# AdaLN and FFN layer with eight experts, two per token: six of them on gathered slots instead of on all tokens

## The chip, the cores and the metric

The kernel runs on one core of one Trainium2 chip. The metric is the device time of one execution in microseconds (us). A core has a matrix engine (TensorE, in profiles PE, its weight loads PEld), VectorE (DVE), ScalarE (ACT), GpSimd (POOL) and SyncE (SP), which here only issues DMAs. The engines run their own programs and wait for each other on semaphores.

## The reference

1024 tokens of 128 features (two batches of 512). A gate gives each token a weight for each of eight experts; the two largest are kept as they are (not scaled to one) and the others are zero. Each expert is a three-layer network. Their weighted sum goes through an fp8-like matmul, and the input is added.

```python
xn = rms_w * (x * rsqrt(mean(x * x) + EPS))
gate_w = softmax(xn @ wg_W + wg_b + (genre_embed @ gg_W + gg_b))
topk_w, topk_i = top_k(gate_w, 2)
cw = sum(one_hot(topk_i, 8) * topk_w[..., None], axis=-2)
h1 = relu(einsum('bsh,ehm->bsem', x, W1) + b1)        # H=128 -> M=256
h2 = relu(einsum('bsem,emn->bsen', h1, W2) + b2)      # 256 -> 256
out_e = einsum('bsen,enh->bseh', h2, W3) + b3         # 256 -> 128
cond = einsum('bseh,bse->bsh', out_e, cw)
q = fp8_e4m3(bf16(cond) / s_in) @ fp8_e4m3(kernel / s_k) * (s_in * s_k)
out = x + (bf16(q) + bias)
```

## The kernel before

Every expert runs for every token. The work is cut into 16 units: expert u // 2 on half u % 2 of the tokens, 512 columns (the last four units are in another order, so that the two halves of the tokens end one after the other). Features lie on partitions, tokens along the free dimension.

All large matmuls work in float32r, a form of float32 that the engine takes with one stream of the columns but with fewer bits. For full accuracy each operand is split into a high part (a rounded copy) and a low part (the rest), and a product becomes three matmuls, hi·hi, lo·hi and hi·lo (`products`, L797 to L804):

```python
for wh, wl, mh, ml in parts:
    for a, b in ((wh, mh), (wl, mh), (wh, ml)):
        last = pe.matmul(bank, a, b, start=start and n == 0, stop=stop and n == passes - 1)
```

A unit has 6 such matmuls in layer 1 (two blocks of 128 outputs), 12 in layer 2 (two blocks, two blocks of inputs) and 6 in layer 3, 24 in all, each with 512 columns and 128x128 weights. `early_layer2` (L829) is layer 2 with the matmuls that need the low part put last.

Around them, per unit: ACT applies bias and ReLU from PSUM to SBUF (L433, L445, two of 128x512 each) and makes the high part of h1 (L437); DVE makes the high part of h2 (L638), both low parts (L587, L630), and mixes the result of layer 3 into the sum (`mix`, L656: (o + b3) * weight of the token, then `add`, L664). The weight of each token lies along the free dimension, and so is needed on every partition: it is transposed, stored to DRAM and read back broadcast to 128 partitions (`cw_bc`). The weights of an expert are loaded by SP into two slots, split by ACT (L425) and POOL (L339), one expert ahead.

Before this the input is transposed on TensorE (`transpose_x`, L794), the gate is computed (`gate`, L875) and the top two are chosen on DVE (L596 to L623, a chain of small instructions, each waiting for the one before it). They lie beside units 0 to 3.

The order of each engine's work is written out by hand. The middle of TensorE's program is

```python
for s in range(MIDDLE, U - 1):
    layer1(s + 1)
    layer2(s)
    if s - 1 < U - 2:
        layer3(s - 1)
```

The end: the sum is rounded to bf16 (`cond_out`), divided by the scale in two parts (`q_a` on ACT L524, `q_v` on DVE L672), rounded to fp8's grid by adding and subtracting a number of the right exponent (L675, L678, L772, L773), multiplied by the quantized kernel (L936), with a matmul that carries NaN marks (L933), turned to bf16 (L530), bias added (L779), input added (L780), stored (L318). For the first half of the tokens this lies beside the last units and partly on POOL (L406, L408, L413, L414). After the last layer 3 it is left for the second half alone, in two pieces of 256 columns (`PIECES`), which take turns on each stage.

POOL also makes constants, computes 1/rms (L348), the two parts of 1/scale (L363 to L375, small instructions that wait for each other), and prepares the kernel for its rounding (L382 to L384). It issues four small DMAs at the start (L331 to L334).

## Time and profile before

| | us |
|---|---|
| median of 3 runs | 121.78 (120.4 to 122.56) |
| the profiled execution, its own time | 120.19 |
| its span in the profile | 118.4 |
| time of it outside the span | 1.8 |

The span runs from the first to the last recorded event. Busy times are of instructions; matmuls are pipelined, so that their recorded durations overlap, and the distance from one start to the next is what one costs. "Idle before" is the wait of the engine just before a group, with the releaser. The chain of waits goes back from the last instruction to what released each step. The granted clock (PEclk) is a share of 2.4 GHz: 1.0 is 2.4 GHz and 0.5 is 1.2 GHz.

### The profile page before, as it was taken

The numbers are of one execution on the slowest core, as the hardware profiler recorded it, in microseconds if no ns is written. First come the engines' busy times: TensorE is split into PE (matmuls) and PEld (weight loads), VectorE is DVE, ScalarE is ACT, GpSimd is POOL, SyncE is SP. The second block draws the span as 40 slices with busy tenths as digits, with TensorE's granted clock in tenths as the row PEclk, the third lists the DMA queues.
The fourth block names the chain that finished last, engine by engine and source line by source line (L and its number), as shares of the span: only waits on it lengthen the run. The fifth ranks groups of instructions, "written<-read, shape, count | busy, mean of one in ns | idle before, by whom it ended". The sixth has DMA issues, their size and how long they took to land.

```text
span 118.4 us, 1432 instructions
## 1 busy us (share of the span) xinstructions
PE 102.5 (87%) x434; PEld 79.9 (67%) x434; DVE 97.0 (82%) x140; ACT 77.8 (66%) x123; POOL 46.5 (39%) x67
## 2 busy tenths in 40 slices
PE   6794999998699999999999999999999999954030
PEld 2473878875586888788887878887888887722020
DVE  1558288456699988599999999999999998899972
ACT  4347806999882835995868786868667596740730
POOL 7718850981964003145350705080512200062180
PEclk9999558999999999999999999999999999999755
DMA  3577300112849992310230041001000000000005
GB/s 123 116 215 185 101 0 0 36 61 57 316 154 271 388 397 74 116 61 6 69 108 0 0 114 63 0 0 44 6 0 0 0 0 0 0 0 0 0 3 177
DMA packets 8535, 9.65 MB, mean 82 GB/s; under 512 B 1640, under 2 KB 7120, under 8 KB 8528
## 3 DMA queue, kind: packets, MB, share of 16 engines
q1 hardware_dynamic: 8400, 9.56, 25.0%
q8 instruction: 3, 0.05, 0.2%
q14 instruction: 4, 0.03, 0.1%
q0 software_dynamic: 128, 0.00, 0.1%
HBM read 9.01 MB, written 0.56 MB: 81 GB/s over the span
## 4 chain that ended last, share of the span: by engine, by line
PE 78%; DVE 10%; ACT 4%; issue 3%; POOL 1%; DVEq 0%; ACTq 0%
PE z L802 48%; PE o_ps L802 17%; PE z L839 2%; PE z L787 2%; PE z L840 2%; PE z L845 2%; DVE x_tok L780 1%; DVE weighted L656 1%; POOL w_lo L339 1%; PE misc L794 1%; ACT h_hi L456 1%; ACT x_hi L462 1%; ACT h L457 1%; DVE total L748 1%; DVE q_v L672 1%
## 5 line engine op out<-in xcount | busy, mean ns | idle before, releaser
L339 POOL TENSOR_TENSOR w_lo<-w_raw,w_hi 128x256 fp32r<-128x256 f32 (+1 forms) x23 | 28.8, 1267 | 51.3 <-ACT w_hi L425 51.3
L433 ACT ACTIVATE h<-z,bias_all 128x512 f32<-128x512 f32 x32 | 20.9, 688 | 11.7 <-PE z L802 11.7
L587 DVE TENSOR_TENSOR h_lo<-h,h_hi 128x1024 fp32r<-128x1024 f32 x16 | 19.9, 1244 | 4.3 <-ACT h_hi L437 4.2
L445 ACT ACTIVATE h<-z,bias_all 128x512 f32<-128x512 f32 x28 | 18.6, 679 | 7.3 <-PE z L802 4.5
L630 DVE TENSOR_TENSOR h_lo<-h,h_hi 128x1024 fp32r<-128x1024 f32 x14 | 20.5, 1464 | 2.4 <-ACT h_hi L471 2.0
L802 PE MATMUL z<-h_lo,w_hi 128*128 128x512 f32 x56 | 22.3, 397 | 0.0
L802 PE MATMUL z<-h_hi,w_lo 128*128 128x512 f32 x56 | 22.2, 396 | 0.0
L802 PE MATMUL z<-h_hi,w_hi 128*128 128x512 f32 x56 | 22.1, 395 | 0.0
L437 ACT ACTIVATE h_hi<-h 128x1024 fp32r<-128x1024 f32 x16 | 17.0, 1062 | 0.5
L638 DVE CAST h_hi<-h 128x1024 fp32r<-128x1024 f32 x12 | 15.3, 1276 | 1.7 <-ACT h L445 1.5
L802 PE MATMUL o_ps<-h_hi,w_hi 128*128 128x512 f32 x32 | 13.2, 412 | 1.5 <-DVE h_lo L646 1.4
L425 ACT ACTIVATE w_hi<-w_raw 128x256 fp32r<-128x256 f32 (+1 forms) x24 | 10.9, 480 | 4.3 <-DMA w_raw<-in_L_cond_W_dram 4.3
L802 PE MATMUL z<-x_hi,w_hi 128*128 128x512 f32 x30 | 12.0, 400 | 1.4 <-POOL w_lo L339 1.4
L802 PE MATMUL o_ps<-h_lo,w_hi 128*128 128x512 f32 x32 | 12.7, 396 | 0.0
L802 PE MATMUL o_ps<-h_hi,w_lo 128*128 128x512 f32 x32 | 12.6, 394 | 0.0
L802 PEld LDWEIGHTS z<-h_hi,w_lo 128*128 128x128 f32 x56 | 10.6, 189 | 2.5
L802 PEld LDWEIGHTS z<-h_hi,w_hi 128*128 128x128 f32 x56 | 10.5, 188 | 2.5
L802 PEld LDWEIGHTS z<-h_lo,w_hi 128*128 128x128 f32 x56 | 10.5, 188 | 2.5
L802 PE MATMUL z<-x_hi,w_lo 128*128 128x512 f32 x30 | 12.0, 399 | 0.0
L802 PE MATMUL z<-x_lo,w_hi 128*128 128x512 f32 x30 | 11.9, 398 | 0.0
L656 DVE SCALAR_TENSOR_TENSOR weighted<-o_ps,bias_all,cw_bc 128x512 f32<-128x512 f32 x13 | 9.6, 742 | 0.5 <-PE o_ps L802 0.5
L802 PEld LDWEIGHTS o_ps<-h_hi,w_hi 128*128 128x128 f32 x32 | 6.0, 187 | 4.3 <-DVE h_lo L646 1.6
(139 smaller groups left out, 140.8 us busy)
## 6 DMA issues: line engine op xcount, KB each, us to landing
cw_bc<-cw_by_expert SPq DMA_DIRECT2D x8, 512.0 KB, 6.4
w_raw<-in_L_cond_W_dram SPq DMA_DIRECT2D x16, 128.0 KB, 2.3
w_raw<-in_L_cond_W_dram SPq DMA_DIRECT2D x8, 256.0 KB, 2.9
x_tok<-in_x_dram SPq DMA_DIRECT2D x2, 256.0 KB, 3.0
out_dram<-x_tok SPq DMA_DIRECT2D x1, 256.0 KB, 2.0
out_dram<-x_tok SPq DMA_DIRECT2D x2, 128.0 KB, 2.0
bias_rows<-in_L_cond_b_dram SPq DMA_DIRECT2D x2, 8.0 KB
k_raw<-in_L_ffn_kernel_dram SPq DMA_DIRECT2D x1, 32.0 KB, 3.0
```

Source lines behind the costliest of these rows:

```text
L339: pool.tensor_tensor(w_lo[l][:, slot, :, :], w_raw[l][:, slot, :, :], w_hi[l][:, slot, :, :].bitcast(F32), ALU.subtract).then_inc(w_lo_rea ...
L425: act.activation(w_hi[l][:, slot, :, :], w_raw[l][:, slot, :, :], ACT.Copy).then_inc(w_hi_ready[l], 1)
L433: act.activation(h1[:, slot, m, :], z1[m][:, :], ACT.Relu, bias=bias_cols[:, 0, expert, m:m + 1])\
L437: act.activation(h1_hi[:, slot, :, :], h1[:, slot, :, :], ACT.Copy).then_inc(h1_hi_ready, 1)
L445: act.activation(h2[:, slot, m, :], z2[m][:, :], ACT.Relu, bias=bias_cols[:, 1, expert, m:m + 1])\
L587: dve.tensor_tensor(h1_lo[:, slot, :, :], h1[:, slot, :, :], h1_hi[:, slot, :, :].bitcast(F32), ALU.subtract).then_inc(h1_lo_ready, 1)
L630: dve.tensor_tensor(h2_lo[:, slot, :, :], h2[:, slot, :, :], h2_hi[:, slot, :, :].bitcast(F32), ALU.subtract)\
L638: dve.tensor_copy(h2_hi[:, slot, :, :], h2[:, slot, :, :]).then_inc(h2_hi_ready, 1)
L656: dve.scalar_tensor_tensor(into, o_ps[slot][:, :], b3_cols[:, expert:expert + 1], cw_bc[:, expert, half * N:(half + 1) * N], ALU.add, ALU. ...
L787: pe.matmul(z1[1][:, :], warm[:, 0:P], warm[:, :], start=True, stop=True)
L802: last = pe.matmul(bank, a, b, start=start and n == 0, stop=stop and n == passes - 1)
L839: pe.matmul(z2[m][:, :], w_hi[1][:, w_slot, k, cols], h1_hi[:, slot, k, :], start=k == 0, stop=False)
```

## The change

Two experts (`DENSE = 2`, experts 0 and 1) stay as they were: units 0 to 3, split float32r matmuls, all tokens. The other six run on slots. Each token has up to two places among them, one for each of its choices. The slots of each expert are filled up to whole tiles of 256 (`TILE`); 13 tiles (`NT`) are enough for every choice of the tokens, and all 13 are always run, with 26 blocks of 128 slots (`NBLK`).

Placement. DVE marks the members of each expert, TensorE sums them up by ten small matmuls with triangles and ones, DVE turns the counts into the number of tiles of each expert, the slot of each choice, and one-hot tables; TensorE inverts these tables by 16 small matmuls (`table`), and 16 more give each slot its weight (`cw_table`). The results are `from_row` and `to_row` (26 columns of row numbers) and `expert_of` (13 numbers).

Per tile: SP and ACT read the expert's number into a register (`value_load`). SP loads W1, W2, W3 of that expert into one of four slots (`SLOTS`). POOL gathers two blocks of 128 rows of x by indirect DMA. TensorE transposes them, DVE copies them to SBUF. The three layers are 2, 4 and 2 plain float32 matmuls of 256 columns, with bias and ReLU on ACT. TensorE transposes the result back, DVE multiplies by the slot's weight, and POOL scatters two blocks of rows to DRAM by indirect DMA, to row `k * 1024 + token`. SP has cleared these 2048 rows before. After the last scatter SP reads both rows of each token back, DVE adds them, TensorE transposes, and the end of the kernel follows for all tokens, now in four pieces of 256 columns, on DVE and ACT alone.

ACT's reading of the expert's number stands at the head of `sparse_relu1`. The diff, cut to its core; in the order SP, POOL, ACT, DVE, TensorE:

```diff
+TOP_K = 2
+DENSE = 2
+TILE = 256
+SLOTS = 4
-    U = 2 * E
+    U = 2 * DENSE
+    NT = (TOP_K * TOKENS + (TILE - 1) * SE) // TILE
+            def load_tile_weights(j):
+                expert = sp.value_load(expert_of[0:1, j:j + 1], min_val=0, max_val=SE - 1)
+                wait(sp, os_ps, j - SLOTS + 1)
+                for l, W in enumerate((W1, W2, W3)):
+                    sp.dma_start(ws[l][:, j % SLOTS, :, :],
                                 W[bass.ds(expert + DENSE, 1), :, :].rearrange("e (k p) n -> p (e k) n", p=P))
...
+            sp.wait_ge(scattered, 16 * NBLK)
+            for h in range(2):
+                sp.dma_start(back[:, h, :, :].rearrange("p k (t h) -> p k t h", h=H), rows[:, :, h * HT:(h + 1) * HT, :])\
                    .then_inc(back_loaded[h], 16)
...
+            pool.memset(zero_rows[:, :], 0.0).then_inc(zero_rows_ready, 1)
+            pool.wait_ge(from_row_ready, 1)
+            for j in range(NT):
+                for b in range(j * BPT, (j + 1) * BPT):
+                    pool.indirect_dma_start(out=xg[:, b, :], out_offset=None, in_=x_rows,
+                                            in_offset=bass.IndirectOffsetOnAxis(ap=from_row[:, b:b + 1], axis=0))\
                        .then_inc(gathered[j], 16)
...
+            pool.wait_ge(rows_cleared, 16)
+            pool.wait_ge(to_row_ready, 1)
+            for j in range(NT):
+                pool.wait_ge(o_slots_ready, j + 1)
+                for b in range(j * BPT, (j + 1) * BPT):
+                    pool.indirect_dma_start(out=sparse_out[:, :], out_offset=bass.IndirectOffsetOnAxis(ap=to_row[:, b:b + 1], axis=0),
+                                            in_=o_slots[:, b, :], in_offset=None)
...
+            for s in range(NT + 2):
+                if s < NT:
+                    sparse_relu1(s)
+                if 0 <= s - 1 < NT:
+                    sparse_relu2(s - 1)
+                if 0 <= s - 2 < NT:
+                    sparse_output(s - 2)
...
+            def sparse_x(j):
+                dve.wait_ge(xsT_ps, j + 1)
+                dve.tensor_copy(xsT[:, j % 2, :], misc[0][:, 0:TILE]).then_inc(xsT_ready, 1)
+            def sparse_store(j):
+                dve.wait_ge(osT_ps, j + 1)
+                dve.tensor_tensor(o_slots[:, j * BPT:(j + 1) * BPT, :], misc[1][:, 0:TILE].rearrange("p (b h) -> p b h", h=H),
+                                  cw_slot[:, j * BPT:(j + 1) * BPT].unsqueeze(2).to_broadcast([P, BPT, H]), ALU.mult)\
+                    .then_inc(o_slots_ready, 1)
+            for j in range(4, NT):
+                sparse_store(j - 4)
+                sparse_x(j)
...
-            for s in range(MIDDLE, U - 1):
-                layer1(s + 1)
-                layer2(s)
-                if s - 1 < U - 2:
-                    layer3(s - 1)
+            def sparse_layer1(j):
+                for m in range(MT):
+                    pe.matmul(z1[j % 2][:, m * TILE:(m + 1) * TILE], ws[0][:, j % SLOTS, 0, m * P:(m + 1) * P],
+                              xsT[:, j % 2, :], start=True, stop=True).then_inc(zs1_ready, 1)
+            sparse_transpose(0)
+            for s in range(NT + 3):
+                if s < NT:
+                    sparse_layer1(s)
+                if s + 1 < NT:
+                    sparse_transpose(s + 1)
+                if 0 <= s - 1 < NT:
+                    sparse_layer2(s - 1)
+                if 0 <= s - 2 < NT:
+                    sparse_layer3(s - 2)
+                if 0 <= s - 3 < NT:
+                    sparse_back(s - 3)
```

Three places in the order of the instructions, with their waits. The first is TensorE in the middle of its program. Before, one step of 24 matmuls; here its layers 2 and 3 (`z2` is the bank of layer 2, `o_ps` that of layer 3):

```order
222 L802 MATMUL z2_0<-h1_hi,w2_hi 128x512 [waits h2_ready,h1_lo_ready,w2_lo_ready]
223 L802 MATMUL z2_0<-h1_hi,w2_lo 128x512
224 L802 MATMUL z2_0<-h1_lo,w2_hi 128x512
228 L802 MATMUL z2_1<-h1_hi,w2_hi 128x512 [waits h2_ready]
234 L802 MATMUL o_ps1<-h2_hi,w3_hi 128x512 [waits mixed,h2_lo_ready]
240 L802 MATMUL z1_0<-x_hi,w1_hi 128x512 [waits h1_ready,w1_lo_ready]
```

Now, the step s = 3 and the start of the step s = 4:

```order
158 L1045 MATMUL z1_1<-xsT,ws1 128x256 [waits hs1_ready,xsT_ready,h1_ready,ws1_loaded3]
159 L1045 MATMUL z1_1<-xsT,ws1 128x256
160 L1035 MATMUL misc0<-ident,xg 128x128 [waits xsT_ready,gathered4]
161 L1035 MATMUL misc0<-ident,xg 128x128
162 L1056 MATMUL z2_0<-hs1,ws2 128x256 [waits hs2_ready,hs1_ready,h2_ready,ws2_loaded2]
163 L1056 MATMUL z2_0<-hs1,ws2 128x256 x3
164 L1068 MATMUL o_ps1<-hs2,ws3 128x256 [waits hs2_ready,mixed,ws3_loaded1]
165 L1068 MATMUL o_ps1<-hs2,ws3 128x256
166 L1077 MATMUL misc1<-ident,o_sb 128x128 [waits o_sb_ready]
167 L1077 MATMUL misc1<-ident,o_sb 128x128
168 L1045 MATMUL z1_0<-xsT,ws1 128x256 [waits hs1_ready,xsT_ready,h1_ready,ws1_loaded0]
```

A step has 8 matmuls of 256 columns and 4 transposes where it had 24 matmuls of 512; layer 1 of the next tile waits for `xsT`, the transposed input that DVE copies.

The second place is DVE in the same stretch. Before:

```order
60 L587 TENSOR_TENSOR h1_lo<-h1,h1_hi 128x1024 [waits h1_hi_ready]
61 L638 CAST h2_hi<-h2 128x1024 [waits l3_done,h2_ready]
62 L630 TENSOR_TENSOR h2_lo<-h2,h2_hi 128x1024 [waits h2_hi_ready]
63 L656 SCALAR_TENSOR_TENSOR weighted<-o_ps0,bias_all,cw_bc 128x512 [waits summed,cw_bc_loaded2,l3_done]
64 L664 TENSOR_TENSOR total<-total,weighted 128x512 [waits summed,mixed]
```

Now (`xg<-misc1` is `sparse_store`, `xsT<-misc0` is `sparse_x`):

```order
81 L772 COPY xsT<-misc0 128x256 [waits zs1_ready,xsT_ps]
82 L777 TENSOR_TENSOR xg<-misc1,cw_slot 128x256 [waits osT_ps]
83 L772 COPY xsT<-misc0 128x256 [waits zs1_ready,xsT_ps]
84 L777 TENSOR_TENSOR xg<-misc1,cw_slot 128x256 [waits osT_ps]
85 L772 COPY xsT<-misc0 128x256 [waits zs1_ready,xsT_ps]
```

Row 82 stores tile 0 and stands ahead of row 83, the copy of tile 4's input; in the same way each copy from tile 4 on stands behind the store of the tile four before it.

The third place is POOL. In the stretch where it split weights (L339), it now has:

```order
34 L425 MEMSET zero_rows 128x2048
35 L430 DMA xg<-in_x_dram,from_row 128x128 [waits from_row_ready]
36 L430 DMA xg<-in_x_dram,from_row 128x128 x25
37 L444 CAST s_hi<-scales 128x2 [waits warm_ready,inv_ready]
54 L462 TENSOR_TENSOR k_v<-k_v,k_a 128x128 [waits pool_chain]
55 L469 DMA sparse_out<-xg,to_row 5376x128 [waits o_slots_ready,to_row_ready,rows_cleared]
56 L469 DMA sparse_out<-xg,to_row 5376x128
57 L469 DMA sparse_out<-xg,to_row 5376x128 [waits o_slots_ready]
```

All 26 gathers stand first, then the 18 instructions of the scales and the kernel (rows 37 to 54), then the 26 scatters, two by two.

## Rows read from the trace of the kernel before

**Rows 1.** Page: span, and busy time of each engine.

```profile
span 118.4 us, 1432 instructions
PE 102.5 (87%) x434; PEld 79.9 (67%) x434; DVE 97.0 (82%) x140; ACT 77.8 (66%) x123; POOL 46.5 (39%) x67
```

**Rows 2.** Chain of waits in order of time: start, us, what.

```profile
7.11 0.45 PE misc L794 x4
...
60.59 4.19 PE z L802 x18
64.78 1.40 PE o_ps L802 x6
...
106.19 0.75 DVE weighted L656
...
115.63 0.42 DVE x_tok L780
```

**Rows 3.** Stretches: busy us (instructions) of PE, PEld, DVE, ACT, POOL; PEclk, DMA share, GB/s.

```profile
14.00:18.50 4.50, 4.50 (x12) 3.63 (x13) 3.74 (x13) 0.95 (x2) 2.07 (x10) 0.50 0.07 20
60.00:100.00 40.00, 40.00 (x173) 32.32 (x172) 39.04 (x42) 29.89 (x46) 11.74 (x9) 1.00 0.07 19
108.00:118.40 10.40, 1.19 (x9) 0.76 (x8) 6.85 (x18) 3.20 (x7) 3.14 (x2) 0.64 0.14 51
```

**Rows 4.** Timeline, first 20 us: start, us, engine, line, out<-in, idle before.

```profile
10.54 0.38 PE L897 MATMUL o_ps<-genre_rhs,genre_lhs 34*128 34x8 f32 x2 [1.83 <-DVE genre_lhs L580]
10.98 1.23 DVE L587 TENSOR_TENSOR h_lo<-h,h_hi 128x1024 fp32r<-128x1024 f32 x1 [0.49 <-ACT h_hi L437]
18.34 0.22 DVE L608 TENSOR_TENSOR ties<-rest,second 128x64 f32<-128x64 f32 x1
18.59 0.23 DVE L609 TENSOR_TENSOR ties<-ties,order 128x64 f32<-128x64 f32 x1
```

**Rows 5.** Groups by shape: line, engine, operation, count, busy us, mean ns, idle before.

```profile
L445 ACT ACTIVATE h<-z,bias_all 128x512 f32<-128x512 f32 x28 | 18.6, 679 | 7.3 <-PE z L802 4.5 <-PE z L845 2.9
L437 ACT ACTIVATE h_hi<-h 128x1024 fp32r<-128x1024 f32 x16 | 17.0, 1062 | 0.5
L530 ACT ACTIVATE y_bf<-z,s_both 128x256 bf16<-128x256 f32 x2 | 0.9, 474 | 1.4 <-PE z L936 1.4
L557 DVE TENSOR_TENSOR x_sq<-x_tok 128x512 f32<-128x512 f32 x1 | 0.7, 691 | 2.1 <-DMA x_tok<-in_x_dram 2.1
L672 DVE SCALAR_TENSOR_TENSOR q_v<-cond_out,inv_hi,q_a 128x256 f32<-128x256 bf16 x2 | 0.9, 484 | 0.2 <-ACT q_a L524 0.2
L766 DVE TENSOR_TENSOR cond_out<-q_a,total 128x256 bf16<-128x256 f32 x2 | 0.7, 416 | 0.0
L675 DVE TENSOR_SCALAR q_m<-q_v 128x256 int32<-128x256 int32 x2 | 0.5, 284 | 0.0
L669 DVE COPY cw_rows<-misc 64x128 f32<-64x128 f32 x1 | 0.3, 275 | 0.0
L383 POOL TENSOR_SCALAR k_v<-k_raw,inv_hi 128x128 f32<-128x128 bf16 x1 | 1.5, 1489 | 0.1
```

**Rows 6.** Timeline of POOL: its DMA issues, first and last of the scales' instructions.

```profile
2.01 0.80 POOL L331 DMA_DIRECT2D condT<-in_cond_dram  x1
2.81 0.53 POOL L332 DMA_DIRECT2D genre_rhs<-in_L_cond_gg_W_dram  x1
...
12.78 0.18 POOL L363 CAST s_hi<-scales 128x2 fp32r<-128x2 f32 x1
...
16.44 0.26 POOL L375 TENSOR_TENSOR s_both<-scales 128x1 f32<-128x1 f32 x1
```

**Rows 7.** DMA issues: out<-in, count, KB each, us from issue to landing; POOL's queue's packets.

```profile
q0 software_dynamic: 128, 0.00, 0.1%
...
x_tok<-in_x_dram SPq DMA_DIRECT2D x2, 256.0 KB, 3.0
...
genre_rhs<-in_L_cond_gg_W_dram POOLq DMA_DIRECT2D x1, 1.0 KB, 2.6
```

More of the change, by code:

```diff
@@ L534, in _ @@
+            act.wait_ge(scales_ready, 2)
+            low_quotient(0)
+            low_quotient(1)
+            nan_marks(0)
+            nan_marks(1)
+            low_quotient(2)
+            low_quotient(3)
+            to_bf16(0)
+            to_bf16(1)
+            nan_marks(2)
+            nan_marks(3)
+            to_bf16(2)
+            to_bf16(3)
+        @program.vector
         def _(dve):
@@ L783, in _ @@
+            finish(0)
+            for stage in (piece_up, piece_down):
+                stage(2)
+                stage(3)
+            for n in range(1, len(PIECES)):
+                finish(n)
+        @program.tensor
         def _(pe):
@@ new lines, in _ @@
+            pe.matmul(misc[0][:, 0:(T + 1) * SE], ones[:, :], offset[:, :], start=True, stop=False)
+            pe.wait_ge(member_ready, 1)
+            pe.matmul(places, tri[:, :], member[:, :, :].rearrange("p t e -> p (t e)"), start=False, stop=False)
+            for t in range(T):
+                later = T - t
+                last = pe.matmul(misc[0][:, (t + 1) * SE:(T + 1) * SE].rearrange("p (t e) -> p t e", e=SE), ones[:, :],
+                                 member[:, t:t + 1, :].to_broadcast([P, later, SE]), start=False, stop=t == T - 1)
@@ L916, in _ @@
-            for s in range(MIDDLE, U - 1):
-                layer1(s + 1)
-                layer2(s)
-                if s - 1 < U - 2:
-                    layer3(s - 1)
-            layer2(U - 1)
-            late_layer3(U - 2)
-            late_layer3(U - 1)
+            pe.wait_ge(code_block_ready, 1)
+            for c in range(4):
+                pe.wait_ge(in_column_ready, c + 1)
+                for n in range(c * TK // 4, (c + 1) * TK // 4):
+                    last = pe.matmul(table, in_column[:, n, :], code_block[:, n, :], start=n == 0, stop=n == TK - 1)
@@ new lines, in _ @@
+            last.then_inc(table_ps, 1)
+            layer3(1)
+            layer2(3)
+            pe.wait_ge(from_row_ready, 1)
+            pe.wait_ge(cw_block_ready, 1)
+            for n in range(TK):
+                last = pe.matmul(cw_table, in_column[:, n, :], cw_block[:, n, :, :].rearrange("p v b -> p (v b)"),
+                                 start=n == 0, stop=n == TK - 1)
+            last.then_inc(cw_table_ps, 1)
+            pe.wait_ge(cwT_ready, 1)
+            layer3(2)
+            pe.wait_ge(mixed, 1)
@@ new lines, in sparse_layer2 @@
+            def sparse_layer2(j):
+                pe.wait_ge(ws_loaded[1][j % SLOTS], 16 * (j // SLOTS + 1))
+                pe.wait_ge(h2_ready, 2 * U)
+                wait(pe, hs2_ready, (j - 1) * MT)
+                pe.wait_ge(hs1_ready, (j + 1) * MT)
+                for m in range(MT):
+                    for k in range(MT):
+                        last = pe.matmul(z2[j % 2][:, m * TILE:(m + 1) * TILE],
+                                         ws[1][:, j % SLOTS, k, m * P:(m + 1) * P],
+                                         hs1[:, j % 2, k, :], start=k == 0, stop=k == MT - 1)
+                    last.then_inc(zs2_ready, 1)
@@ new lines, in sparse_layer3 @@
+            def sparse_layer3(j):
+                pe.wait_ge(ws_loaded[2][j % SLOTS], 16 * (j // SLOTS + 1))
+                pe.wait_ge(mixed, U)
+                wait(pe, o_sb_ready, j - 1)
+                pe.wait_ge(hs2_ready, (j + 1) * MT)
+                for k in range(MT):
+                    last = pe.matmul(o_ps[j % 2][:, 0:TILE], ws[2][:, j % SLOTS, k, :],
+                                     hs2[:, j % 2, k, :], start=k == 0, stop=k == MT - 1)
+                last.then_inc(os_ps, 1)
```

804 lines of the change are left out of this document (443 added, 361 removed).

## The prediction

> **What bounds the kernel now.** I read the page first. TensorE is busy for 102.5 of 118.4 us [rows 1]. The table by stretches says that from 60 to 100 us it is busy in every microsecond at clock 1.00, while DVE, at 39.0 of 40, is nearly as full [rows 3]. The chain of waits then gives the price of a unit: 18 matmuls of layers 1 and 2 in 4.19 us and 6 of layer 3 in 1.40, so 5.6 us for 24 matmuls of 512 columns, 0.233 us each [rows 2]. DVE is second only because of this: it follows TensorE's beat. Twelve units become sparse, 12 x 5.6 = 67 us of this. That is all that the change can take from. Ahead of the units and behind them the chain goes through small steps: from the last layer 3 (its mix starts at 106.19) to the last addition (ends at 116.05) [rows 2], then 2.35 us for the store of the output, to 118.4.
>
> **Matmuls of the sparse tiles.** A tile has 8 plain float32 matmuls of 256 columns. The only plain float32 matmul in the trace is L897: the program issues one, the trace has two records [rows 4]. It has 8 columns, so its price per column is not shown. From below, two records that each stream once: 2 x 0.233 / 2 = 0.233 us for 256 columns. The kernel before computes a float32 product as three of the four products of halves; all four, two in each record, would be 4 x 0.117 = 0.467 us, my upper end at this clock. I take 0.467, since three products is the nearest row and a plain product cannot leave out more than the split one does. So 8 x 0.467 = 3.73 us, and 4 transposes at 0.45 / 4 = 0.11 [rows 2]: 4.2 us a tile, 54.6 for 13. At the lower end 2.3 a tile, 30 in all. The Trainium skill ("FP8 and Floating Point Precision", TensorE Precision Notes) says that true float32 takes 4 passes through the array. By that the sum is the one that I take; the two records of rows 4 agree with it and don't prove it.
>
> Against 67 us the change thus saves only 12.5 us of matmul time: 13 x 256 slots are 54% of 6 x 1024 tokens, but each column costs 4 streams in place of 3, and the transposes come on top.
>
> **A wait inside each step.** The order of DVE (rows 82 and 83 of its order above) has the store of tile j - 4 ahead of the copy of tile j's input. The store waits for the transposes that TensorE does last in step j - 1, and TensorE can't begin step j, layer 1 of tile j, without the copy. The transposes to that copy were ready long before. So from step 4 on TensorE stands still for one store, 0.42 (L766, 256 columns), one copy of 256 columns, 0.35 (0.275 for 128 in L669), and about 0.25 for the drain and two semaphores: 1.0 us [rows 5]. Nine steps: 9 us. Below it is zero, if the matmul queue hides it; above 1.5 each. I take 1.0: nothing else stands ready in TensorE's program. ACT has 5 instructions of 0.47 (L530) a step [rows 5] and a register load; that fits beside 5.2 us as long as the load is under 2.5. SP's loads of 512 KB a tile have a full step and land in about 3 us [rows 7].
>
> **Before the first tile.** Everything below is needed before layer 1 of tile 0, and little of it lies beside matmuls of use. DVE is free at 12.2 (the low part of h1, 10.98 + 1.23); 16 small instructions at 0.25 (18.34 to 18.59) give the members at 16.2 [rows 4]. TensorE has by then begun layer 2 of unit 0, at 13.5, at half clock as before (0.50 from 14 to 18.5) [rows 3]: 12 x 0.43 = 5.1, then layer 1, 1.4, then ten small ones, 1: at 21. DVE's chain to the tables: 8 small, 2.0, two of 416 elements, 1.2, four of 512 at 0.69 (L557), 2.8 [rows 5]: 27. A copy and the low part of h2, 1.5: 28.6, for which layer 3 of unit 0 has waited since 25. Then 1.4 + 2.8 of matmuls and 16 small ones, 2: 34.8, and DVE gives `from_row` at 35.5. Five more small ones, a low part (1.2): 37.9. Layers 3 and 2: 42.1. ACT's two ReLUs and one copy of unit 3, 2 x 0.68 + 1.06 = 2.4 [rows 5], a low part, 1.2, layer 3, 1.4, transposes and a copy, 0.7: **48 us**. From below 43, if the clock stays high and the waits are shorter; from above 54, if SP, POOL and the one-hot tables come late. In the kernel before, four units' work at this place ends about 8 us sooner, by the units that are left (12 x 5.6 back from 107 is 40).
>
> **The end of the tiles.** 48 + 54.6 + 9 + 1 (the last step waits for ACT) = 112.6, store at 113.2.
>
> **POOL.** Its plain DMAs take 0.53 us, and 0.80 with 64 elements [rows 6]; POOL's queue has 128 packets in all [rows 7]. An indirect one of 128 rows is not shown. With 0.27 more for 64, 128 rows give 0.53 + 0.54 = 1.07 us. From below 0.53. From above I allow 2.0, since the index has to be read too. At 1.07: gathers from 35.5 to 63, 18 instructions of the scales and the kernel, 3.9 us (12.78 to 16.70) [rows 6] and 3.6 for the three on the kernel, the longest of which took 1.5 (L383) [rows 5]: 71. The first store is ready at about 65, so POOL catches up at 2.1 a tile against 5.2, and only the last pair of scatters counts: 2.1 us. Price c at which it decides: 35.5 + 7.5 + 52 c = 115.3, c = 1.39.
>
> **The way through DRAM,** all on the path. Scatters to 115.3, landing 2.1 after the issue (2.6 less 0.53) [rows 6, 7]: 117.4. Two reads of 512 KB: 256 KB took 3.0 [rows 7], so 3.3 and, one behind the other, 4.7: 122.1.
>
> **The end.** Two sums of 512, 0.69 each, the second after its read: 122.8. On DVE, in order: for the first half 2 x 0.42, ACT's part 0.5, 2 x 0.48, 4 x 0.28, 4 x 0.42 [rows 5]: 127.4; for the second half the same up to the rounding, 3.4; then one finish (0.8), the rounding, 1.7, the other three finishes, 2.4 and ACT between, 0.5: 136. Store 2.35: a span of **138**. Before, this end took 12.2 us from mix to the span's end, since half the tokens were done beside the last units and POOL took part; now it is 16.
>
> **The sum.** 138 + 1.8 outside the span is 139.8, against 120.19 of the profiled execution. The median of before is 1.3% above that execution: 139.8 x 1.013 = 141.6. I say **141 us**. By parts: start +8, matmuls -12.5, waits in the steps +10, scatters and reads +9, end +4.
>
> **Rivals.**
> 1. POOL decides. An indirect DMA of 1.6 us: 35.5 + 7.5 + 83.2 = 126.2 in place of 115.3, so 152; at 2.0 it is 173. For it: 52 issues on one engine that has had four. Against: the rows give 1.07. Beside it a page: the Trainium skill ("SBUF — State Buffer", Who interferes with whom) says that POOL's making of descriptors is held up while DVE runs a copy in its two-port mode. Here most of DVE's copies in the tiles read PSUM, and no row shows such a hold-up. Chance 0.2.
> 2. The wait in the steps is hidden or half as long: 132 to 136. For it: the drain and semaphores are my estimate. Against: the last transposes of a step stand directly ahead of layer 1 of the next, with nothing between. Chance 0.15.
> 3. The clock falls in the tiles. Before, it fell to 0.50 after a stretch of small matmuls and waits, and to 0.64 behind 108 [rows 3]. At half clock 54.6 becomes 109 and the time 195; for a third of the tiles, 159. Against: 80% busy steps. Chance 0.08.
> 4. The other side, faster: a plain float32 matmul streams only twice. The tiles then take 30 + 10 and would end 24.6 us sooner. POOL must follow: with c below 0.9 it does, and the time is 141 - 24.6 = 116. At c = 1.07 POOL's 98.6 takes the place of 90.7, and the time is 124. It decides from 0.33 us for 256 columns downward. Against: three products before were all needed. Chance 0.06, half of it with such a c and so faster.
> 5. The change doesn't run fewer slots than it says: no, the 13 tiles are fixed in the program.
>
> **How the numbers follow.** My forecast, 137 to 147, has 0.51. Rivals 1 and 3 reach up, 2 and 4 down. The range of 8 in 10: 129 to 158, which holds the start's 43 to 54, c up to 1.7 and steps without a wait. A measurement tells about 2% from no change. Faster by over 2% (under 119.3): 0.03 from rival 4 and 0.01 for what I don't see; within 2%: 0.04, between rivals 4 and 2; slower: 0.92.
>
> **What would show it.** In the profile after: a plain 256-column matmul's pairs start 0.47 apart; the idle of TensorE before layer 1 of a tile is ended by DVE's `xsT`, nine times, 1 us; L430 and L469 last about 1.1 us each and POOL idles between scatters; the first L1045 starts near 48; the reads L362 are issued near 117, and DVE bounds the last 16 us. I am wrong if the pairs are 0.23 apart, if POOL is busy to the last scatter, or if the tiles' PEclk is under 0.9.

## The result, and the profile after

| | before | after |
|---|---|---|
| median, us | 121.09 (120.23 to 122.56, 4 runs) | 141.03 (140.43 to 141.35, 4 runs) |
| profiled execution, us | 120.19 | 140.91 |
| its span, us | 118.4 | 139.2 |

The ratio is 1.167, 95% interval 1.156 to 1.178: slower by a sixth. The forecast was 141. Some executions of a kernel are some per cent slower than its others (of `e7_end` 133.07 and 133.43, of `e11_warm` 129.75 and 129.96, of the kernel before up to 122.75), and the ratios leave those out, while the medians here and below have them in.

The page of the kernel after: the span, busy time, the granted clock in 40 slices, shares of the chain, and groups (busy us, mean ns | idle time before, and what ended it).

```profile
span 139.2 us, 1775 instructions
PE 96.0 (69%) x456; PEld 75.8 (54%) x456; DVE 57.2 (41%) x147; ACT 56.1 (40%) x111; POOL 71.3 (51%) x110
PEclk9999999658959999999999999999999998555555
PE 51%; DVE 25%; DMA 7%; issue 6%; ACT 4%; POOL 3%; POOLq 1%; SPq 1%; DVEq 0%; ACTq 0%
...
L469 POOL DMA_INDIRECT sparse_out<-xg,to_row x26 | 25.0, 962 | 18.7 <-DVE xg L777 12.9
L430 POOL DMA_INDIRECT xg<-in_x_dram,from_row x26 | 25.3, 974 | 18.0 <-DVE from_row L743 10.4
...
L1045 PE MATMUL z<-xsT,ws 128*128 128x256 f32 x52 | 14.2, 395 | 9.7 <-DVE xsT L772 9.7
```

TensorE was the bound before, busy for 102.5 of 118.4 us [rows 1]. It is now busy for 96.0 of 139.2, and no engine is near full. Its busy time fell by 6.5 us and the span grew by 20.8, so TensorE stands still for 27.3 us more than before. The 6.5 are a difference too: from 50 to 119 us, which holds the tiles, it is busy for 53.4 us, where from 40 to 107 us before, which holds the twelve units, it was busy for 65.6; the stretches ahead of these and behind them take 5.6 more than before. The stretches say where the idle time is.

The table by stretches of the kernel after (columns as in [rows 3]):

```profile
27.00:38.00 11.00, 8.21 (x34) 6.81 (x34) 3.64 (x10) 2.32 (x3) 1.20 (x2) 0.77 0.58 194
38.00:49.00 11.00, 10.62 (x46) 8.54 (x47) 6.84 (x12) 2.32 (x3) 8.56 (x9) 0.84 0.85 239
...
64.00:104.00 40.00, 32.56 (x159) 26.80 (x157) 6.04 (x16) 16.98 (x40) 24.28 (x40) 1.00 0.49 139
...
119.00:139.20 20.20, 4.58 (x24) 2.97 (x24) 11.47 (x34) 4.87 (x12) 0.00 (x0) 0.50 0.25 82
```

In the tiles (64 to 104) TensorE is busy for 81%, where 60 to 100 us had 100% [rows 3]; DVE has gone from 39 of 40 us to 6. Behind 119 us TensorE has 4.6 us of work in 20, at 1.2 GHz (0.50).

The chain of waits of the kernel after, in order of time (start, us, what): the front up to the tables' end, one step, and the way out.

```profile
27.55 2.90 PE o_ps L917 x6
30.45 0.43 PE z L939
...
34.07 1.70 PE misc L1013 x16
35.80 0.20 DVE row_of L742
36.02 0.18 DVE from_row L743
...
63.52 1.10 PE z L1045 x4
64.62 0.22 PE misc L1035 x2
64.84 1.73 PE z L1056 x8
66.56 0.86 PE o_ps L1068 x4
67.43 0.23 PE misc L1077 x2
67.72 0.31 issue
68.03 0.42 DVE xsT L772
68.58 1.10 PE z L1045 x4
...
110.83 0.44 DVE xg L777
...
117.84 2.22 DMA sparse_out<-xg,to_row
120.07 4.04 DMA zero_rows<-sparse_out
124.20 0.70 DVE weighted L828
```

Read one step from the top. Eight records of L1056 take 1.73 us, and they are four plain matmuls of 256 columns: 0.432 us each, against my 0.467. From L1045 at 63.52 to the next at 68.58 is 5.06 us, of which 3.9 are work of TensorE (the step of `e1_copy_first` below, which has no wait). The rest, 1.17 us, is the path from its last transpose through DVE and back. DVE's timeline in the same step shows why that path is long:

```profile
67.68 0.42 DVE L777 TENSOR_TENSOR xg<-misc,cw_slot 128x256 f32<-128x256 f32 x1 [4.31 <-PE misc L1077]
68.03 0.41 DVE L772 COPY xsT<-misc 128x256 f32<-128x256 f32 x1
```

DVE slept for 4.31 us on the store's input, while the input of the copy queued behind it had been ready since 64.8.

### The profile page after: what moved, and what is told of

It reads as the page before. It is cut to its first block, busy times and chain, and to the rows that moved or that the text cites. A ratio compares the mean times of both kernels' runs of the same rounds, so it can differ in the third digit from the quotient of the medians.

```text
span 139.2 us, 1775 instructions
## 1 busy us (share of the span) xinstructions
PE 96.0 (69%) x456; PEld 75.8 (54%) x456; DVE 57.2 (41%) x147; ACT 56.1 (40%) x111; POOL 71.3 (51%) x110
## 4 chain that ended last, share of the span: by engine, by line
PE 51%; DVE 25%; DMA 7%; issue 6%; ACT 4%; POOL 3%; POOLq 1%; SPq 1%; DVEq 0%; ACTq 0%
PE z L1056 16%; PE z L1045 10%; PE o_ps L1068 7%; PE o_ps L917 5%; DVE xsT L772 3%; DMA zero_rows<-sparse_out 3%; POOL sparse_out L469 3%; DMA x_tok<-in_x_dram 3%; DVE h_lo L628 3%; DVE in_column L734 2%; PE misc L1035 2%; PE z L939 2%; PE z L940 2%; PE misc L1077 2%; DMA sparse_out<-xg,to_row 2%
## 5 line engine op out<-in xcount | busy, mean ns | idle before, releaser
L469 POOL DMA_INDIRECT sparse_out<-xg,to_row x26 | 25.0, 962 | 18.7 <-DVE xg L777 12.9
L430 POOL DMA_INDIRECT xg<-in_x_dram,from_row x26 | 25.3, 974 | 18.0 <-DVE from_row L743 10.4
L1056 PE MATMUL z<-hs,ws 128*128 128x256 f32 x104 | 24.6, 379 | 0.0
L1045 PE MATMUL z<-xsT,ws 128*128 128x256 f32 x52 | 14.2, 395 | 9.7 <-DVE xsT L772 9.7
L537 ACT ACTIVATE hs<-z,bias_all 128x256 f32<-128x256 f32 x26 | 10.9, 471 | 23.6 <-PE z L1045 23.4
L1056 PEld LDWEIGHTS z<-hs,ws 128*128 128x128 f32 x104 | 18.8, 190 | 2.1
L546 ACT ACTIVATE hs<-z,bias_all 128x256 f32<-128x256 f32 x26 | 11.0, 471 | 14.2 <-PE z L1056 14.2
L1045 PEld LDWEIGHTS z<-xsT,ws 128*128 128x128 f32 x52 | 9.0, 189 | 12.7 <-issue 12.0
L500 ACT ACTIVATE h<-z,bias_all 128x512 f32<-128x512 f32 x8 | 5.1, 685 | 17.2 <-PE z L945 17.2
L939 PE MATMUL z<-h_hi,w_hi 128*128 128x512 f32 x16 | 7.7, 481 | 1.4 <-issue 1.4
L386 POOL TENSOR_TENSOR w_lo<-w_raw,w_hi 128x256 fp32r<-128x256 f32 (+1 forms) x5 | 6.0, 1202 | 4.3 <-ACT w_hi L480 4.3
L940 PE MATMUL z<-h_hi,w_lo 128*128 128x512 f32 x16 | 7.3, 454 | 0.0
```

The lines of the kernel that those rows point to most:

```text
L430: pool.indirect_dma_start(out=xg[:, b, :], out_offset=None, in_=x_rows, in_offset=bass.IndirectOffsetOnAxis(ap=from_row[:, b:b + 1], axis=0))\
L469: pool.indirect_dma_start(out=sparse_out[:, :], out_offset=bass.IndirectOffsetOnAxis(ap=to_row[:, b:b + 1], axis=0), in_=o_slots[:, b, :], ...
L537: act.activation(hs1[:, j % 2, m, :], z1[j % 2][:, m * TILE:(m + 1) * TILE], ACT.Relu, bias=bias)\
L546: act.activation(hs2[:, j % 2, m, :], z2[j % 2][:, m * TILE:(m + 1) * TILE], ACT.Relu, bias=bias)\
L939: pe.matmul(z2[m][:, :], w_hi[1][:, expert, k, cols], h1_hi[:, slot, k, :], start=k == 0, stop=False)
L940: pe.matmul(z2[m][:, :], w_lo[1][:, expert, k, cols], h1_hi[:, slot, k, :], start=False, stop=False)
```

## The experiments

Ratios are to the kernel before, with their 95% intervals.

**1 and 2. The wait in the steps, and POOL.** `e1_copy_first` swaps two instructions of DVE (the diff below). `e2_pool_free` leaves those and moves POOL's 18 instructions on scales and kernel ahead of the gathers; the reciprocal that they need goes ahead of a low part on DVE. `e3_both` has both edits.

```diff
             for j in range(4, NT):
-                sparse_store(j - 4)
                 sparse_x(j)
+                sparse_store(j - 4)
```

> Against the changed kernel only the order of DVE in the tiles: the copy of tile j's input now stands ahead of the store of tile j - 4. Theory A (TensorE's wait for DVE in each of nine steps is on the path, and POOL's queue is the next bound right behind it): steps of 3.8 us in place of 5.07, TensorE's idle time before L1045 ended by xsT falls from 9.7 us to about 1, its last store near 102; POOL then works without a pause from its first gather at 36.5: 26 x 1.25, 5.9 for the scales, 26 x 1.26 gives 108.1 for the end of the last scatter against 118.8. Time 130 us, POOL idle for less than 1 us between the scatters. Theory B (the wait is the only bound, POOL follows in time): 9 x 1.25 = 11 us, also 130, but POOL still pauses between its pairs. Theory C (the wait is covered by something else that ends as late, such as the weights' loads): 139 to 141, and the idle time gets another releaser.

> Against the changed kernel only: the 18 instructions of the scales and of the kernel's preparation stand ahead of the gathers on POOL (it idles there for 10 us), and DVE's reciprocal that they need is earlier. Theory A: POOL catches up before tile 7 anyway, its end is set by TensorE's last tiles; no change, 140.5 to 141.5. Theory D (POOL's queue as a whole sets the end of the scatters): 5.9 us less, 135.

> Both edits. Theory A: now the 5.9 us count, since POOL is the bound once the wait is gone: 36.5 + 32.5 + 32.8 = 101.8 for POOL's queue alone, against TensorE's last store near 102, plus the scatters of the last tiles that come faster than POOL takes them, some 3 us: 105; time 127. Theory B: the same as with the first edit alone, 130.

| | median, us | ratio |
|---|---|---|
| `e1_copy_first` | 130.42 | 1.083 (1.074 to 1.093) |
| `e2_pool_free` | 141.39 | 1.173 (1.163 to 1.184) |
| `e3_both` | 130.70 | 1.085 (1.076 to 1.094) |

The stretch of the steps in `e1_copy_first`:

```profile
64.00:95.00 31.00, 31.00 (x160) 27.01 (x159) 6.45 (x16) 16.79 (x41) 23.78 (x39) 1.00 0.63 179
```

TensorE is busy in all 31 us, and a step takes 3.9 us. Two lines of DVE's order were worth 10.6 us, half of the loss. POOL's freer queue was worth nothing in either kernel: in `e2_pool_free` it still sat idle for 18.7 us ahead of its scatters. `e3_both` missed my 127, which had assumed that POOL would be late once the steps were short. It wasn't: after the last tiles' stores six scatters stand back to back in any case, and TensorE's last tiles set when they begin (100.91 us in `e1_copy_first`, 101.36 in `e3_both`). Theory A had the last scatter of `e1_copy_first` end at 108.1 by POOL's queue alone, and it ended at 108.2. That is luck, since `e3_both` freed this queue and its last scatter came no sooner (107.73 by 107.22).

**3. The price of the matmuls.** `e4_one_stream` is `e3_both` with the tiles' matmuls made float32r on the high halves of expert 0's weights. It leaves out the low halves and the other experts' weights (they are still loaded and waited for).

```diff
-        xsT = sb("xsT", [P, 2, TILE], F32)
+        xsT = sb("xsT", [P, 2, TILE], F32R)
...
-                                         ws[1][:, j % SLOTS, k, m * P:(m + 1) * P],
+                                         w_hi[1][:, 0, k, m * P:(m + 1) * P],
```

> Both edits, and the tiles' matmuls in float32r with one stream of 256 columns in place of two records: the low parts are left out, and the weights are the high parts of expert 0 in place of the tile's own, which are still loaded and waited for. If a plain float32 matmul costs four streams, L1045, L1056 and L1068 now start 0.11 us apart in place of 0.216 for each of twice as many records, and a tile's 8 matmuls take 0.9 us in place of 3.46. Theory A: the end hardly follows, since POOL's queue is the bound: last scatter near 102.5, time 124. Theory E (TensorE is still the bound in the kernel with both edits): 13 x 2.6 = 34 us less, under 100.

Measured: 124.81 us, 1.039 (1.028 to 1.050). POOL's timeline (its last scatter), and the stretch ahead of that:

```profile
101.63 0.96 POOL L469 DMA_INDIRECT sparse_out<-xg,to_row  x1 [0.31 <-issue]
```

```profile
83.00:103.00 20.00, 0.00 (x0) 0.00 (x0) 0.41 (x1) 0.00 (x0) 15.02 (x16) 0.51 0.14 49
```

TensorE was done at 83 and stood still for 20 us, while POOL issued without a pause: 0.96 us and 0.31 us behind each, so 1.27 a piece, 66 us for 52. This is the floor that rival 1 spoke of. It lies at 125, not above 141. So, with the first gather at 36.5 us as here, cheaper products could not have made this change faster: even with a quarter of the streams and without the wait in the steps it is 4% slower than before. The floor moves with the first gather. By an estimate from the rows of `e12_scales_dve` below, whose first gather starts at 32.8 us, 52 issues of 1.27 would end at 98.8, where its last one ended at 101.0. My rival 4 had POOL take over at 124; that it takes over is shown, though here with the edits of `e3_both` and at 1.27 us in place of 1.07.

**4. The front.** `e5_low_part_first` moves one line of DVE: the low part of h2 of unit 0, for which TensorE waits, ahead of the four one-hot tables.

```diff
+            h2_low(0)
             QUARTER = TK // 4
             for c in range(4):
...
-            h2_low(0)
```

> Against the changed kernel only: on DVE the low part of unit 0's h2 (L628) stands ahead of the four instructions of the one-hot table in place of behind them. Theory F (the first tile waits for a chain through DVE, and TensorE's 5.0 us of idle time from 22.5 to 27.5 is on it): layer 3 of unit 0 starts near 24.5 in place of 27.55, the table's matmuls near 31 in place of 34, the first gather near 33.5 in place of 36.5, layer 1 of tile 0 at 47 in place of 50. Time 138 us, clock of TensorE in this stretch higher, which may give 1 us more. Theory G (the start is bound by DVE's total work or by POOL and the loads): the table comes 1.2 us later, and layer 1 of tile 0 stays at 50 or later; 141 to 142.

Measured: 138.11 us, 1.145 (1.140 to 1.151), 2.9 us less than after. The index tables' matmuls (L1013) begin at 30.15 in place of 34.07, and the first L1045 at 47.26 in place of 50.03. The low part takes 1.14 us and stood behind 2.95 us of one-hot tables. TensorE waited for it through those, and the matmuls of the tables stand behind that layer in TensorE's order, so they came late as well.

**5. The last scatters.** `e8_half_scatters` scatters only the first block of each tile, and SP waits for 13 scatters in place of 26; the results of half the slots are left out.

```diff
-                for b in range(j * BPT, (j + 1) * BPT):
+                for b in range(j * BPT, j * BPT + 1):
```

> Against the changed kernel: POOL scatters only the first of a tile's two blocks; the second is left out, so half of the slots' results never reach the output. Theory H (the last three tiles are stored faster than POOL scatters them: stores at 110.8, 112.2 and 113.3, six scatters of 1.26 from 111.5 to 118.8): the last scatter now starts at 113.8 and ends at 114.8, 4 us sooner, and the time is 137. Theory I (the scatters' landing in DRAM or the reads bound the end): 1.3 us less, for one issue, 139.7.

Measured: 137.65 us, 1.140 (1.133 to 1.148). POOL's timeline, the last three of 13:

```profile
112.04 0.96 POOL L469 DMA_INDIRECT sparse_out<-xg,to_row  x1 [1.85 <-DVE xg L777]
113.45 0.96 POOL L469 DMA_INDIRECT sparse_out<-xg,to_row  x1 [0.46 <-DVE xg L777]
114.71 0.96 POOL L469 DMA_INDIRECT sparse_out<-xg,to_row  x1 [0.30 <-issue]
```

The last scatter begins 3.1 us earlier (117.84 after) and the time falls by 3.4. In the kernel after, POOL has over 18 us of idle time ahead of its scatters and still puts 3 us on the path, since the stores of the last three tiles come within 2.4 us and three pairs of scatters take 7.6.

**6. The way back and the end.** `e7_end` is `e1_copy_first` with four reads of 256 KB and sums in four pieces, and with POOL doing the last additions of two of the four pieces. `e9_all` adds the edit of `e5_low_part_first`.

```diff
-                sp.dma_start(back[:, h, :, :].rearrange("p k (t h) -> p k t h", h=H), rows[:, :, h * HT:(h + 1) * HT, :])\
+                sp.dma_start(back[:, h, :, c0:c1].rearrange("p k (t h) -> p k t h", h=H), rows[:, :, t0:t1, :])\
...
+            for n in range(2):
+                link(pool.tensor_tensor(y_part, y_part, bias, ALU.add))
+                pool.tensor_tensor(x_part, x_part, y_part, ALU.add).then_inc(y_out_ready[n], 1)
```

> The copy-first edit, and the end rearranged: the rows are read back in four DMAs of 256 KB in place of two of 512 KB, summed and transposed in four pieces, and POOL, which is idle there, adds bias and input for the first two pieces. Theory J (DVE's own instructions bound the last 15 us): 1.7 us of finishes leave DVE, the four sums cost 0.3 more, the first read lands up to 1 us sooner: 130.4 - 2.4 = 128. Theory K (the end is bound by the waits from engine to engine, not by DVE's work): 130.

> The copy-first edit, the low part first and the rearranged end together. If the three stretches (start, tiles, end) follow one another with nothing hidden: 141.0 - 10.6 - 3 - 2.4 = 125 us. If POOL's queue takes over, now that TensorE is done with the tiles sooner: its gathers begin 3 us sooner too, so it does not. Still slower than the kernel before, 121.

`e7_end` took 130.30 and 131.23 us (median of all four 132.15), not less than `e1_copy_first`'s 130.42. That is theory K's number, but not for K's reason, as the rows below show. `e9_all` took 127.41, 1.060 (1.054 to 1.066), 2.4 above my 125, which had counted on 2.4 from the end. The first read landed sooner: 2.7 us after its issue in `e7_end` and 3.6 in `e9_all`, in place of 3.9 in `e1_copy_first`. DVE's timeline in `e7_end` shows what ate this: the same pair of instructions of the first half and of the second.

```profile
117.94 0.75 DVE L869 TENSOR_TENSOR h<-h 128x256 f32<-128x256 f32 x2
...
121.96 0.95 DVE L809 TENSOR_SCALAR h<-x_sq 128x256 f32<-128x256 f32 x2
122.83 1.69 DVE L869 TENSOR_TENSOR h<-h 128x256 f32<-128x256 f32 x2
```

```profile
122.72 0.71 POOL L477 TENSOR_TENSOR y_bf<-y_bf,bias_bc 128x256 bf16<-128x256 bf16 x1
123.51 0.73 POOL L478 TENSOR_TENSOR x_tok<-x_tok,y_bf 128x256 f32<-128x256 f32 x1
```

While POOL adds (121.15 to 124.24), DVE's pair goes from 0.75 to 1.69 us. In the same 3 us L806 and L809 take 0.95 in place of 0.49. In `e1_copy_first`, without POOL's help, the pair of the second half took 0.75. The help costs DVE, which is the path, about what POOL takes off it. This is the rule of the Trainium skill ("SBUF — State Buffer", Who interferes with whom): a DVE instruction with two SBUF inputs contends with a POOL instruction that reads SBUF, and one in a two-port mode contends with POOL as well. The trace agrees for L869, which has two SBUF inputs. L806 and L809 have one; they fit the second part of the rule, but no row shows their mode.

**7. All edits together.** `e10_start_and_reads` is `e3_both` with two low parts moved ahead of the one-hot tables, a third ahead of the wait for `table_ps`, and four reads, nothing on POOL at the end. `e11_warm` adds to this 46 matmuls of a constant tile while TensorE waits for the scatters.

```diff
+            h2_low(0)
+            h1_low(2)
             QUARTER = TK // 4
...
-            h2_low(0)
-            h1_low(2)
...
+            h2_low(1)
             dve.wait_ge(table_ps, 1)
...
-            h2_low(1)
```

```diff
+            for _ in range(46):
+                pe.matmul(z1[0][:, :], warm[:, 0:P], warm[:, :], start=True, stop=True)
```

> e3_both (copy to xsT ahead of the store; scale and kernel work ahead of the gathers on POOL) with two more edits. At the front DVE makes the low part of layer 2 of unit 0 ahead of its index work, and that of unit 1 ahead of its wait for the tables. At the end the results are read back by four DMAs of 256 KB and summed in four pieces, all on DVE. Theory K (the path is one chain: front, thirteen steps, last scatters, reads, DVE's last work, and each edit takes its own part from it): 4.8 us from the front (e9_all's 127.4 against e7_end's 132.2 for the same edit) and 1.3 us from the first read (2.7 us to landing against 4.0), so 130.7 - 6.1 = 124.6, or 121 to 123 if the second low part, moved past the wait for the tables, also closes part of TensorE's idle time before layer 3. Theory L (POOL's queue becomes the bound as the front gets shorter, since the gathers and scatters take 52 x 1.27 us and the six scatters of the last three tiles stand behind a full queue): not below 127. Told apart by POOL's idle time ahead of the scatters in the last 15 us: above 2 us under K, near 0 under L.

> e10_start_and_reads with 46 matmuls of a constant bf16 tile on TensorE after its last sparse step, written to a bank of PSUM that nobody reads before it is overwritten; they stand in the time in which TensorE waits for scatters and reads. Theory M (the granted clock of 0.50 in the last 20 us follows TensorE's idle time, and its 24 transposes and identity matmuls of the end stand on the path): the clock there rises to 1.00 for at least the first of them, a 128-column float32 matmul of the weighted terms goes from 0.43 us towards 0.22, and the time falls by 0.5 to 1.5 us against e10_start_and_reads. Theory N (DVE's last work is the path and TensorE's matmuls lie beside it): within 0.3 us of e10_start_and_reads, whatever the clock.

`e10_start_and_reads`: 129.91 us, 1.081 (1.079 to 1.084), 5 us above K's 124.6. Part of this is K's own sum: it took 4.8 us for the front from `e7_end`'s 132.15. From 130.30 and 131.23 it is 3.4, and K gives 126.0, still 4 too low. L ("not below 127") has the number but not the reason: POOL paused for 1.7, 1.4 and 0.6 us among its last scatters, so its queue wasn't full. What it did was hold up the front. Its timeline in `e10_start_and_reads`:

```profile
29.18 1.10 POOL L438 CAST s_hi<-scales 128x2 fp32r<-128x2 f32 x1 [0.93 <-DVE inv L743]
...
37.92 1.31 POOL L456 TENSOR_TENSOR k_v<-k_v,k_a 128x128 f32<-128x128 f32 x1
39.40 1.16 POOL L461 DMA_INDIRECT xg<-in_x_dram,from_row  x1 [0.18 <-issue]
```

The edit of `e2_pool_free`, which had cost nothing with late tables, now held the first gather up by 8 us: the row numbers were there at 31.5, and POOL was busy with scales from 29.2 to 39.2. TensorE then waited 4.5 us for the gathered rows, and its clock, 1.00 up to 44 us, fell to 0.50 from 46 to 52 (the first eight records of layer 2 took 3.15 us in place of 1.73):

```profile
44.00:50.00 6.00, 3.58 (x9) 2.41 (x10) 2.11 (x5) 0.84 (x2) 4.47 (x6) 0.54 0.39 113
```

`e11_warm`: 129.21, 1.070 (1.063 to 1.076). The first two pairs of transposes behind the warm matmuls took 0.41 us each in place of 0.66, which is the clock of theory M. The gain in time is less sure than M has it. By the ratios it is 1.3 us, by the profiled executions 0.7, and of these 0.7 the last scatter, which stands ahead of anything that the warm matmuls can change, was already 0.34 sooner. From the last scatter to the end of the span there is 0.4 us between the two, which lies between M (0.5 to 1.5) and N (up to 0.3).

**8. The scales on DVE, and an earlier store.** `e12_scales_dve` is `e11_warm` (with 40 warm matmuls) with POOL's 18 instructions given to DVE, a few behind the store of each of the steps 5 to 10. `e13_layer3_first` also puts layer 3 of tile j-2 ahead of layer 2 of tile j-1, with ACT in the matching order and DVE's stores one step earlier.

```diff
             for j in range(4, NT):
                 sparse_x(j)
                 sparse_store(j - 4)
+                if j in BETWEEN:
+                    BETWEEN[j][0](*BETWEEN[j][1:])
```

```diff
+                if 0 <= s - 2 < NT:
+                    sparse_layer3(s - 2)
                 if 0 <= s - 1 < NT:
                     sparse_layer2(s - 1)
-                if 0 <= s - 2 < NT:
-                    sparse_layer3(s - 2)
-                if 0 <= s - 3 < NT:
-                    sparse_back(s - 3)
+                if 0 <= s - 2 < NT:
+                    sparse_back(s - 2)
```

> e11_warm with the work on the scales and on the kernel's values taken from POOL, where in e11_warm it stood ahead of the gathers from 29.2 to 39.2 us, and given to DVE, in six portions, one behind the store of each of the steps 5 to 10 (40 warm matmuls in place of 46). Theory P (in e10_start_and_reads and e11_warm these 10 us on POOL ate what the earlier tables had won: DVE had the row numbers at about 31 us, the first gather began at 39.4): the first gather begins at 31 to 32, TensorE's first sparse matmul at 39 to 40 instead of 46.5, and TensorE, which no longer waits there, keeps its clock at 1.00, where the stretch from 44 to 50 us had 0.50 to 0.54. All later times move by 6 to 9 us: 120 to 123. Theory Q (POOL's queue sets the end: 31.5 + 26 x 1.27 = 64.5, and 26 scatters of 1.27 behind that): scatters not done before 98 in any case, and the time at least 98 + 26 to the end in e11_warm (last scatter 108.4, time 129.2, so 20.8) = 119, so Q bounds it only below. If the time stays above 127, both are wrong and the weights' transfers or the tables hold the first tile.

> e12_scales_dve with layer 3 of tile j-2 ahead of layer 2 of tile j-1 in each step on TensorE and the matching order on ACT, so that a tile's results are transposed back one step earlier (in the step of layer 3 instead of the one behind it) and DVE stores them one step earlier. Theory R (the end is set by the scatters of the last two or three tiles, which in e10_start_and_reads stood behind one another from 98.3 to 108.4 us while TensorE had been done at 102.7): the last scatter moves by one tile's 2.5 us: 1.5 to 3 us less than e12_scales_dve. Theory S (POOL's queue is full from the first gather on once the front is short): no gain, within 0.5 us of e12_scales_dve; POOL's idle time ahead of the scatters of the last 15 us is then near 0 in both.

`e12_scales_dve`: 122.53 us, 1.021 (1.018 to 1.024). `e13_layer3_first`: 122.81, 1.024 (1.018 to 1.029). The same stretch, and POOL's first gather, in `e12_scales_dve`:

```profile
44.00:50.00 6.00, 5.39 (x28) 4.70 (x28) 3.17 (x6) 3.40 (x8) 4.58 (x5) 1.00 0.47 146
```

```profile
32.77 1.12 POOL L431 DMA_INDIRECT xg<-in_x_dram,from_row  x1 [6.19 <-DVE from_row L717]
```

The gathers begin 6.2 us sooner than in `e11_warm` (32.77 by 39.01), and the clock stays at 2.4 GHz. The time falls by 5.9 us by the ratios, 6.7 by the profiled executions. Theory P was right, though the first sparse matmul came at 42.7 and not at 39 to 40. In `e13_layer3_first` the last scatter begins at 100.06, in `e12_scales_dve` at 100.02, so theory R fell. Its stores do come earlier at first (the third from last at 90.9 in place of 93.0), but at the end its chain of waits goes through ACT's ReLUs, for which TensorE waits 0.95 us in each of its last steps, and TensorE is done later (last transposes at 97.8 in place of 95.1, though its first sparse matmul stood 1.0 us sooner). In both kernels the last scatter ends at 101.0, by different ways: in `e12_scales_dve` six scatters stand behind one another, in `e13_layer3_first` they wait for the late stores. S had the number (no gain), but not the reason: POOL wasn't full at the end, it paused for 3.7 us among the last six scatters.

The best version is thus 13% faster than the kernel after (122.5 against 141.0) and still about 2% slower than the kernel before.

## Why the prediction was right

The time came out as forecast, but no closer than by luck: the terms are off by up to 4 us each, and the errors cancel. By the prediction's own steps:

| step | predicted | measured | |
|---|---|---|---|
| first sparse matmul | 48 | 50.0 | +2.0 |
| matmuls and transposes of 13 tiles | 54.6 | 13 x 3.9 = 50.7 | -3.9 |
| waits in and around the steps, to the last store's end | 10.6 | 113.7 - 50.0 - 50.7 = 13.0 | +2.4 |
| last scatter's rows landed after the last store | 4.2 | 120.1 - 113.7 = 6.4 | +2.2 |
| second read landed | 4.7 | 125.4 - 120.1 = 5.3 | +0.6 |
| from there to the span's end | 15.9 | 139.2 - 125.4 = 13.8 | -2.1 |
| outside the span, and the factor to the median | 3.0 | 141.0 - 139.2 = 1.8 | -1.2 |

- **The wait in the steps** is shown: 1.17 us a step against my 1.0, and taking its cause away gave 10.6 us back (9 x 1.17 = 10.5), where the prediction had 9. What I called "drain and two semaphores" is 0.31 in the chain ahead of the copy.
- **The float32 matmul** costs what four streams of the kernel before cost: 0.432 / 4 = 0.108 us a stream of 256 columns, against 0.233 / 2 = 0.117 [rows 2]. (Against the 0.14 of a 256-column float32r matmul in `e4_one_stream` it is three.) Rival 4 (two streams) is out. So is rival 3: the clock is 1.00 in the tiles, though they are busy for only 81%. The rule that I cited, that true float32 takes 4 passes (the Trainium skill, "FP8 and Floating Point Precision", TensorE Precision Notes), agrees with the trace.
- **Mis-sized: the indirect DMA.** The sum had 1.07 us for one; it is 0.96 on the engine and 0.30 until the next begins, 1.26 in all. That is below the 1.39 from which POOL decides, and `e2_pool_free` shows that POOL didn't. The hold-up by DVE that stood beside rival 1 is small here: the longest of the 52 issues of the kernel after took 1.43 us, the longest of any run 1.77 (`e12_scales_dve`).
- **Wrong in a detail: "only the last pair of scatters counts: 2.1".** Six stood behind the last three stores. After the last store they still took 5.1 us. I had counted stores at the beat of a step, 5.2 us apart, but TensorE's pipeline empties at the end, and they come 1.4 and 1.0 us apart. `e8_half_scatters` puts this at 3.4 us.
- **The front** came 2.0 late. I had the idle time ahead of layer 3 of unit 0 (3.6 us, from 25 to 28.6; measured 5.0) and its effect, but charged it to the change as a fixed cost. It was one line's place, and `e5_low_part_first` has 2.9 us of it back. The clock was not as I had it either, and the errors cancel in part. I took half clock at 14 to 18.5 us, where it was 1.00 (0 to 20), and full clock for the layers behind the two waits, where the granted clock was 0.77 (27 to 38) and 0.84 (38 to 49). The first of them began at 0.43 us a matmul and took 27.55 to 34.07, 6.5 us against my 1.4 + 2.8.
- **The end** was 2.1 shorter than said. I added up single instructions of DVE, whose records overlap: a pair of pieces took 0.41 us (L798, L801) and 0.67 (L860) from start to start, where I had 2 x 0.28 and 2 x 0.42, and the waits for ACT were 0.31 and 0.25 in place of 0.5. The sum has a slip as well, in the other direction: its terms for the first half give 127.9 and not 127.4, so that by its own terms the span is 139. The factor 1.013 was out of place: the profiled execution of after was no faster than its median.
- **A row misread.** The mix at 106.19 [rows 2], from which I counted the end of before, is that of the last unit but one. The last unit's own is L764 at 108.06, so the end of before is 10.3 us from there and not 12.2. By my own 16 the change would then have added 5.7 to it, not 4. Measured, it adds 13.8 - 10.3 = 3.5. The last unit's mix in the chain of before:

```profile
108.06 0.88 DVE q_a L764 x2
```

- **Rival 4's turning point** is 0.31 us by its own terms (16.7 us over 104 matmuls below 0.467), not 0.33. Nothing rests on it.

The change itself, by the runs: where the twelve units were, TensorE's busy time fell by 12.2 us. It would have fallen by some 11 more (an estimate, 13 x 8 x 0.108) if a plain float32 column cost three streams like a split one, and not four. The front and the end took 5.6 of the 12.2 back, by more instructions (174 records in place of 139, and 24 in place of 18) and at the end by a lower clock (0.50 in place of 0.67). Against the 6.5 that are left stand 10.6 us of one swapped pair on DVE, 2.9 us of one misplaced low part, 3.4 us of late scatters, and the serial way through DRAM with the end behind it, about 19 us from the last scatter's landing to the span's end. In the best version this last part is still 18.4 us (102.3 to 120.7), where before it was 10.3 from the last unit's mix to the span's end. That this is what keeps it above before is argued from these rows; no run took it away.

## What to carry to other kernels

Where one engine follows another in steps, order its program by what becomes ready first: an early copy queued behind a late store stalls the engine that bounds the loop, and the profile shows it as an idle time that recurs once a step and ends with the copy. Routing saves rows and adds a serial tail (last scatter, landing, read back, sum); price that tail, and the last steps ahead of it, in which results come faster than inside the loop, before the matmuls. An edit that is free now may sit on the path after the next one, so read the idle time again after each gain rather than add up gains.

## What the runs showed of the hardware that I had not expected

- An indirect DMA of 128 rows of 128 float32 holds POOL for 0.94 to 0.97 us in nearly all issues, whether it gathers or scatters, with 0.30 us behind it: 1.24 to 1.27 us in every run. The exceptions are mostly at the start of the gathers, up to 1.77. The last scatter landed 2.2 us after the start of its issue; the second gather of `e10_start_and_reads` took 4.2.
- A 256-column float32r matmul in `e4_one_stream` took 0.14 us (four in 0.56) where a plain one took 0.432: a third, not a quarter.
- In `e11_warm` the warm matmuls (to 112.4) held the clock at 1.00 for the first two pieces' transposes, at 113.1 and 113.7. At 116.1 the 128-column matmuls took 0.43 us again.
- DVE's instructions with two inputs hold POOL up too. In `e10_start_and_reads` five of POOL's 18 instructions took 0.97 to 1.31 us, each beside a DVE instruction with two SBUF inputs (`s_hi` 1.10 us from 29.18, DVE's low part 1.19 from 29.04); in the kernel before `s_hi` took 0.18 [rows 6]. In `e3_both` it took 2.24 from 26.47, beside two low parts (26.33 to 28.65).
- The clearing write of 1 MB took 9.7 us to land beside the weights' loads, against 3.0 for 256 KB; it was not on the path.
